# Mixture of experts: three-block groups of 360 columns instead of 384

## The chip, the cores and the metric

The kernel runs on one NeuronCore of a Trainium2 chip. Five engines work side by side, each through its own queue and joined by semaphores: TensorE (PE; PEld is its loading of the stationary operand), VectorE (DVE), ScalarE (ACT), GpSimd (POOL) and SyncE (SP), which here issues most of the DMAs. The metric is the device time of one execution in microseconds. Before the change it is 4406.39 us, the median of 3 runs (4405.1 to 4410.22).

## The reference

A block of attention is gated by a mixture of experts, both on the same normalised input:

```python
xn = _layernorm(x, axis=-1)                      # x: 4 x 1024 x 512, so 4096 tokens
s = _L0_attn_ref(xn, Wq, Wk, Wv, Wo)             # 16 heads, 4 key/value heads, causal
g = _silu(_L0_ffn_ref(xn, gate_w, w1, w2, w3))
x = x + s * g
# _L0_ffn_ref, 8 experts, two for each token:
topk_w, topk_idx = jax.lax.top_k(softmax(x_flat @ gate_w), 2)
topk_w = topk_w / jnp.sum(topk_w, axis=-1, keepdims=True)
h = ragged_dot(x_rep_sort, w1, group_sizes)      # 512 -> 1792, rows sorted by expert
h = silu(h) * ragged_dot(x_rep_sort, w3, group_sizes)
out_sort = ragged_dot(h, w2, group_sizes)        # 1792 -> 512
```

4096 tokens with two experts each are 8192 rows. How many an expert gets is known only when the router has run.

## The kernel before

Three stages follow one another. `stage_route` normalises the tokens, computes the router's logits and gives each of the 8192 rows a place. `stage_experts` computes the experts' products over these places, and `stage_attention` does the attention, gathers the two expert rows of each token and mixes them in.

**Places.** The places are blocks of 128. `slots` is a table of 128 lanes by 88 blocks that says which token stands in each place; an empty one points to a row of zeros. The table of places is computed on VectorE by a chain (`link`) in which every operation waits for the one before: `tot` and `inc` are counts of rows per expert and tile and their running sums, `nb` the number of blocks of an expert, `fours` and `threes` how many groups of four and of three blocks it is divided into, `base` the expert's first block, `first_slot` its first place, `t1` the place of each row. `posi` is then parted into block and lane, and sixteen comparisons build the table. After them the chain makes `group_expert` and `group_row`: for each group the expert and the first block. The other engines wait for the last of these (`slots_ready`) before the next stage begins.

**Groups.** `both_loops` runs two loops, first over all groups of four blocks (wide, 512 rows) and then over all groups of three (384 rows). In a group the weights of one expert are streamed in again. All of the 1792 hidden columns are done in MT = 14 steps of 128. Each product is made of three matmuls on high and low parts (`fp32r`): weights high x tokens high, low x high, high x low.

- `up(g, m)`: 2 matrices (w1 and w3) x 4 pieces of the 512 inputs x 3 = 24 matmuls. The stationary operand is a 128 x 128 piece of weights, the moving operand the group's tokens `xth` or `xtl`, 512 or 384 columns.
- ScalarE makes `gate` = silu of the first product, VectorE `h` = gate x second product, ScalarE `hth`, its high part, and VectorE `htl`, the rest. Between these both engines part the weights of two steps ahead into high and low (L801, L849): four pieces in even steps, two in odd ones.
- `down(g, m)`: for each block of the group 3 matmuls, the stationary operand a block of `hth` or `htl` (its columns are rows of tokens), the moving operand 512 columns of w2. They add up in one PSUM bank a block over all steps.

TensorE's queue is in the order up(0), up(1), down(0), up(2), down(1), ... up(13), down(12), then `turn_x` (the transposes of the next group's tokens), down(13). So between up(0) and up(1) there is nothing, and between all later ones a down. GpSimd gathers the next group's tokens as soon as this group's are turned. `keep_x` parts the turned tokens. At a group's end ScalarE and VectorE copy the PSUM banks to `yo`, and one DMA stores it. The weights' loads (SyncE) wait for the parting of what was in their buffer.

Of the kernel before, what the change touches and what calls it, by code (L numbers as in the profile page):

```python
# [105 lines left out]
def stage_route(nc, x, gate_w, sc):  # L106
# [9 lines left out]
    with ExitStack() as ctx:  # L116
# [46 lines left out]
        threes_i = sb("r_threes_i", [P, EXPERTS], I32)  # L163
# [249 lines left out]
        def _(dve):  # L413
# [101 lines left out]
            link(nc.vector.tensor_scalar(nb_i[:, :], nb[:, :], -1.0, float(2 * BLOCKS + 2 * BLOCKS % 4), ALU.mult,
                                         ALU.add))
            link(nc.vector.tensor_scalar(threes_i[:, :], nb_i[:, :], WIDE - 1, None, ALU.bitwise_and))
            link(nc.vector.tensor_copy(threes[:, :], threes_i[:, :]))
            link(nc.vector.scalar_tensor_tensor(out=fours[:, :], in0=threes[:, :], scalar=-3.0, in1=nb[:, :],
                                                op0=ALU.mult, op1=ALU.add))  # L520
            link(nc.vector.tensor_scalar(over[:, :], fours[:, :], 0.25, 0.0, ALU.mult, ALU.min))
            link(nc.vector.tensor_scalar(pairs[:, 0:EXPERTS], fours[:, :], 0.25, 0.0, ALU.mult, ALU.max))
# [12 lines left out]
            link(nc.vector.tensor_scalar(first_slot[:, :], base[:, :], float(P), None, ALU.mult))  # L535
# [3 lines left out]
                                         first_slot[:, :].unsqueeze(2).to_broadcast([P, EXPERTS, TILES]), ALU.add))  # L539
# [55 lines left out]
def stage_experts(nc, w1, w2, w3, wq, wk, wv, tables, sc, early):  # L595
# [8 lines left out]
    with ExitStack() as ctx:  # L604
# [140 lines left out]
        def _(pe):  # L745
# [12 lines left out]
            def up(g, m, n):  # L758
# [38 lines left out]
        def _(act):  # L797
# [12 lines left out]
            def body(g, blocks):  # L810
                n = blocks * P
# [29 lines left out]
        def _(dve):  # L841
# [825 lines left out]
```

## Time and profile before

| | |
|---|---|
| median of 3 runs | 4406.39 us (4405.1 to 4410.22) |
| profiled execution: its own time, its span | 4415.04 us, 4412.8 us |
| TensorE busy over the span | 4178.2 us (95%) |
| VectorE, ScalarE, GpSimd busy | 2436.8, 1885.0, 938.5 us |
| bytes read and written | 327.76 and 58.53 MB, 88 GB/s |

The expert stage lasts from about 159 us to 2131 us of the span, the router stage lies ahead of it and the attention behind it. Busy time is not the end of the matter for TensorE: matmuls are pipelined, and a matmul's printed duration is longer than the distance to the next one's start. Where it is asked how long a row of matmuls takes, the starts of the first and of the one behind the last are to be read.

### The profile page before, as it was taken

Reading aid. Unit: us, or ns where it says so; the run is one execution under the profiler, and the core shown is the slowest. Engines: PE = TensorE matmul, PEld = TensorE weight load, DVE = VectorE, ACT = ScalarE, POOL = GpSimd, SP = SyncE. Lnnn points to the kernel's source line nnn. Section 1 sums busy time; section 2 is a strip of 40 time slices with the busy share of each in tenths; the row PEclk is TensorE's granted clock in tenths of the full one; section 3 lists DMA queues with packets and bytes.
Section 4 is the critical chain, followed back from the end, with each engine's and each line's share of the span. In section 5 each row is a group of like instructions: output and inputs, shape, how many; then the busy total and the mean of one; then the engine's idle time right before and its main releaser. Section 6 shows DMA issues by size and latency. Waiting matters only on the chain.

```text
span 4412.8 us, 65129 instructions
## 1 busy us (share of the span) xinstructions
PE 4178.2 (95%) x21938; PEld 3599.2 (82%) x21938; DVE 2436.8 (55%) x4352; ACT 1885.0 (43%) x3872; POOL 938.5 (21%) x1315
## 2 busy tenths in 40 slices
PE   5699999999999999999899998999989999899997
PEld 4588888888889999999788887888878888787885
DVE  6544444434344444444566666666666666666566
ACT  2333333333334444434344455444554444544444
POOL 5200000000000000000232343333433333323333
PEclk8799999999999999999999999999999999999999
DMA  7653333333334444444300022000130002200002
GB/s 255 203 172 117 116 110 115 116 112 114 109 105 155 137 144 140 152 145 140 89 25 10 24 67 87 11 24 24 55 99 11 24 14 65 82 27 25 16 21 66
DMA packets 302638, 388.31 MB, mean 88 GB/s; under 512 B 14096, under 2 KB 205584, under 8 KB 302480
## 3 DMA queue, kind: packets, MB, share of 16 engines
q1 hardware_dynamic: 282080, 331.02, 23.5%
q0 software_dynamic: 11520, 37.76, 3.0%
q10 hardware_dynamic: 8880, 17.56, 1.0%
q8 instruction: 82, 1.34, 0.1%
q14 instruction: 76, 0.62, 0.0%
HBM read 327.76 MB, written 58.53 MB: 88 GB/s over the span
## 4 chain that ended last, share of the span: by engine, by line
PE 41%; issue 4%; DVE 3%; ACT 2%; DMA 1%; POOL 0%; DVEq 0%; ACTq 0%; POOLq 0%; SPq 0%
PE a_ps L1284 9%; PE a_po L1310 8%; PE a_pm L1234 7%; PE a_pm L1327 6%; PE a_ppt L1298 5%; PE a_pm L1249 3%; PE a_ps L1249 1%; PE a_ppt L1260 1%; PE a_ps L1287 1%; ACT a_wh L1430 1%; DVE a_nmax L1513 1%; DMA a_yg<-expert_out,a_idx 1%; DVE a_wl L1549 0%; ACT a_prob L1407 0%; DVE a_ptl L1525 0%
## 5 line engine op out<-in xcount | busy, mean ns | idle before, releaser
L767 PE MATMUL e_up<-e_xth,e_up_hi 128*128 128x512 f32 (+1 forms) x2128 | 775.1, 364 | 4.6 <-DVE e_xtl L856 4.6
L767 PE MATMUL e_up<-e_xtl,e_up_hi 128*128 128x512 f32 (+1 forms) x2128 | 775.0, 364 | 0.0
L767 PE MATMUL e_up<-e_xth,e_up_lo 128*128 128x512 f32 (+1 forms) x2128 | 774.3, 364 | 0.0
L863 DVE TENSOR_TENSOR e_h<-e_up,e_gate 128x512 f32<-128x512 f32 (+1 forms) x266 | 167.1, 628 | 1085.3 <-ACT e_gate L815 1085.3
L815 ACT ACTIVATE e_gate<-e_up 128x512 f32<-128x512 f32 (+1 forms) x266 | 145.7, 548 | 1150.3 <-PE e_up L767 1150.3
L1162 POOL TENSOR_SCALAR a_prob<-a_prob,a_recip 128x896 f32<-128x896 f32 (+7 forms) x512 | 395.7, 785 | 972.9 <-DVE a_recip L1518 972.0
L1525 DVE TENSOR_TENSOR a_ptl<-a_ppt,a_pth 128x512 fp32r<-128x512 f32 x576 | 386.2, 686 | 330.2 <-ACT a_pth L1417 330.2
L1417 ACT ACTIVATE a_pth<-a_ppt 128x512 fp32r<-128x512 f32 x576 | 331.1, 596 | 530.8 <-PE a_ppt L1298 530.8
L1407 ACT ACTIVATE a_prob<-a_ps,a_nmax 128x896 f32<-128x896 f32 (+7 forms) x512 | 379.2, 742 | 294.6 <-DVE a_nmax L1513 294.5
L767 PEld LDWEIGHTS e_up<-e_xth,e_up_hi 128*128 128x128 f32 x2128 | 400.1, 188 | 54.0 <-issue 5.0
L767 PEld LDWEIGHTS e_up<-e_xth,e_up_lo 128*128 128x128 f32 x2128 | 400.0, 188 | 48.4
L767 PEld LDWEIGHTS e_up<-e_xtl,e_up_hi 128*128 128x128 f32 x2128 | 399.8, 188 | 43.8
L1513 DVE TENSOR_REDUCE a_nmax<-a_ps 128x1 f32<-128x896 f32 (+7 forms) x512 | 375.5, 751 | 43.2 <-PE a_ps L1287 37.0
L730 POOL COPY e_idx<-slots 128x4 int32 x20 | 4.0, 201 | 1786.0 <-PE e_up L754 1785.2
L779 PE MATMUL e_py<-e_down_hi,e_hth 128*128 128x512 f32 x938 | 367.9, 392 | 1.1
L779 PE MATMUL e_py<-e_down_hi,e_htl 128*128 128x512 f32 x938 | 367.7, 392 | 0.0
L779 PE MATMUL e_py<-e_down_lo,e_hth 128*128 128x512 f32 x938 | 367.1, 391 | 0.0
L1298 PE MATMUL a_ppt<-a_ident,a_prob 128*128 128x128 f32 x2304 | 331.1, 275 | 16.8 <-issue 15.1
L849 DVE TENSOR_TENSOR e_up_lo<-e_raw,e_up_hi 128x512 fp32r<-128x512 f32 x540 | 336.7, 685 | 11.6 <-ACT e_up_hi L801 11.4
L1284 PE MATMUL a_ps<-a_kth,a_qth 128*128 128x512 f32 (+3 forms) x768 | 282.8, 368 | 47.1 <-DVE a_ktl L1535 46.9
L1298 PEld LDWEIGHTS a_ppt<-a_ident,a_prob 128*128 128x128 f32 x2304 | 272.0, 141 | 65.2 <-issue 16.2
L801 ACT ACTIVATE e_up_hi<-e_raw 128x512 fp32r<-128x512 f32 x540 | 295.0, 622 | 17.4 <-DMA e_raw<-in_L_ffn_w 17.4
(245 smaller groups left out, 8520.7 us busy)
## 6 DMA issues: line engine op xcount, KB each, us to landing
e_raw<-in_L_ffn_w SPq DMA_DIRECT2D x405, 512.0 KB, 3.8
a_raw<-in_L_attn_Wq SPq DMA_DIRECT2D x16, 1024.0 KB, 5.2
a_raw<-in_L_attn_Wo SPq DMA_DIRECT2D x16, 1024.0 KB, 5.4
expert_out<-e_yo ACTq DMA_DIRECT2D x10, 1024.0 KB, 6.1
r_xin<-in_L_attn_x SPq DMA_DIRECT2D x8, 1024.0 KB, 7.6
xn_rows<-r_xn SPq DMA_DIRECT2D x8, 1024.0 KB, 5.1
xt_hi<-r_xth SPq DMA_DIRECT2D x8, 1024.0 KB, 12.8
xt_lo<-r_xtl SPq DMA_DIRECT2D x8, 1024.0 KB, 13.2
```

Source lines behind the costliest of these rows:

```text
L767: last = nc.tensor.matmul(p_up[m % 2][k][:, 0:n], ws[:, m % ROOM, k, d, :], xs[:, d, 0:n], start=(i == 0), stop=(i == 3 * DC - 1))
L779: last = nc.tensor.matmul(p_y[b][:, :], hs[m % 2][:, b * P:(b + 1) * P], ws[:, m % ROOM, :], start=(m == 0 and i == 0), stop=(m == MT - 1 ...
L849: nc.vector.tensor_tensor(place(up_lo, down_lo, k, m), halves(k, n), place(up_hi, down_hi, k, m).bitcast(F32), ALU.subtract).then_inc(lo_d ...
L1162: nc.gpsimd.tensor_scalar(a, a, recip[i % 2][:, h:h + 1], 1.0, ALU.mult, ALU.mult).then_inc(normed, 1)
L1234: last = nc.tensor.matmul(p_m[:, :], a[:, d, t], w[:, d, 0:GROUP * HD], start=(d == 0 and n == 0), stop=(d == DC - 1 and n == 2))
L1284: last = nc.tensor.matmul(dst[:, a:b], q[:, h, :], k[:, a:b], start=(n == 0), stop=(n == 2 and not diagonal))
L1298: last = nc.tensor.transpose(p_pt[r % 2][:, h * P:(h + 1) * P], prob[i % 2][:, h, k * P:(k + 1) * P], ident[:, :])
L1310: last = nc.tensor.matmul(p_o[:, :], v[:, k, :], p[n % 2][:, :], start=(k == 0 and m == 0), stop=(k == i and m == 2))
L1407: nc.scalar.activation(prob[i % 2][:, h, 0:n], p_s[h % 2][:, 0:n], ACT.Exp, bias=nmax[i % 2][:, h:h + 1], accum_out=total[i % 2][:, h:h + ...
L1417: nc.scalar.activation(pth[n % 2][:, :], p_pt[r % 2][:, :], ACT.Copy).then_inc(p_hi, 1)
L1513: nc.vector.tensor_reduce(nmax[i % 2][:, h:h + 1], p_s[h % 2][:, 0:(i + 1) * P], AX_X, ALU.max, negate=True).then_inc(maxed, 1)
L1525: nc.vector.tensor_tensor(ptl[n % 2][:, :], p_pt[r % 2][:, :], pth[n % 2][:, :].bitcast(F32), ALU.subtract).then_inc(p_lo, 1)
```

## The change

An expert's rows are divided into groups of 512 and of 360. A three-block group still has three blocks of 128 places and still gathers, turns, parts and stores 384 rows. But only the first 120 places of each block hold tokens, and the products work on these: the moving operand of `up` is 3 x 120 columns out of 3 x 128, everything between `up` and `down` is 360 wide and packed, and the stationary operand of `down` is 120 columns.

The diff, cut to its core:

```diff
+LOW = 120
+LOW_GROUP = (WIDE - 1) * LOW
+LOW_PART, LOW_SHIFT = 69906, 23
...
-            link(nc.vector.tensor_scalar(nb_i[:, :], inc[:, TILES - 1:EXPERTS * TILES:TILES], float(P - 1), None,
+            link(nc.vector.tensor_scalar(nb_i[:, :], inc[:, TILES - 1:EXPERTS * TILES:TILES], float(WIDE * P - 1), None,
                                          ALU.add))
...
+            link(nc.vector.tensor_scalar(threes[:, :], nb[:, :], float(LOW_GROUP), None, ALU.is_lt))
+            for b in (2, 3):
+                link(nc.vector.scalar_tensor_tensor(out=threes[:, :], in0=nb[:, :],
+                                                    scalar=float(b * LOW_GROUP - (b - 1) * WIDE * P), in1=threes[:, :],
+                                                    op0=ALU.is_lt, op1=ALU.add))
...
-            link(nc.vector.tensor_scalar(first_slot[:, :], base[:, :], float(P), None, ALU.mult))
+            link(nc.vector.tensor_tensor(first_slot[:, :], base[:, :], fours[:, :], ALU.add))
+            link(nc.vector.tensor_scalar(first_slot[:, :], first_slot[:, :], float(P), None, ALU.mult))
+            link(nc.vector.tensor_scalar(over[:, :], fours[:, :], float(-P), None, ALU.mult))
...
             link(nc.vector.tensor_tensor(te(t1), te(pcnt[:, 0:TE]), et(inc), ALU.add))
+            link(nc.vector.tensor_scalar(iota_i[:, :], t1[:, :], 0.0, float(LOW_PART), ALU.max, ALU.mult))
+            link(nc.vector.tensor_scalar(iota_i[:, :], iota_i[:, :], LOW_SHIFT, None, ALU.logical_shift_right))
+            link(nc.vector.scalar_tensor_tensor(out=t1[:, :], in0=iota_i[:, :], scalar=float(P - LOW), in1=t1[:, :],
+                                                op0=ALU.mult, op1=ALU.add))
+            link(nc.vector.tensor_tensor(te(t1), te(t1),
+                                         first_slot[:, :].unsqueeze(1).to_broadcast([P, TILES, EXPERTS]), ALU.add))
...
+        def rows_of(blocks):
+            return P if blocks == WIDE else LOW
...
-                            last = nc.tensor.matmul(p_up[m % 2][k][:, 0:n], ws[:, m % ROOM, k, d, :], xs[:, d, 0:n],
+                            last = nc.tensor.matmul(p_up[m % 2][k][:, 0:n], ws[:, m % ROOM, k, d, :], xs[:, d, 0:blocks * P].rearrange("p (b t) -> p b t", t=P)[:, :, 0:q],
...
-                        last = nc.tensor.matmul(p_y[b][:, :], hs[m % 2][:, b * P:(b + 1) * P], ws[:, m % ROOM, :],
+                        last = nc.tensor.matmul(p_y[b][0:q, :], hs[m % 2][:, b * q:(b + 1) * q], ws[:, m % ROOM, :],
...
-                    last = nc.scalar.activation(yo[:, b, :], p_y[b][:, :], ACT.Copy)
+                    last = nc.scalar.activation(yo[0:q, b, :], p_y[b][0:q, :], ACT.Copy)
```

In ScalarE's and VectorE's loops `n = blocks * P` becomes `n = blocks * q` with `q = rows_of(blocks)`, so gate, h, hth and htl are 360 wide too.

VectorE's queue in the router, from `nb_i` up to the second write of `pairs`, before:

```order
L509 TENSOR_SCALAR r_nb_i<-r_inc 128x8
L511 TENSOR_SCALAR r_nb_j<-r_nb_i 128x8
L512 CAST r_nb<-r_nb_j 128x8
L515 TENSOR_SCALAR r_nb_i<-r_nb 128x8
L517 TENSOR_SCALAR r_threes_i<-r_nb_i 128x8
L518 CAST r_threes<-r_threes_i 128x8
L519 SCALAR_TENSOR_TENSOR r_fours<-r_threes,r_nb 128x8
L521 TENSOR_SCALAR r_over<-r_fours 128x8
L522 TENSOR_SCALAR r_pairs<-r_fours 128x8
L523 TENSOR_TENSOR r_pairs<-r_threes,r_over 128x8
```

and after:

```order
L514 TENSOR_SCALAR r_nb_i<-r_inc 128x8
L516 TENSOR_SCALAR r_nb_j<-r_nb_i 128x8
L518 CAST r_fours<-r_nb_j 128x8
L519 TENSOR_SCALAR r_nb_j<-r_nb_i 128x8
L520 CAST r_nb<-r_nb_j 128x8
L521 TENSOR_SCALAR r_threes<-r_nb 128x8
L523 SCALAR_TENSOR_TENSOR r_threes<-r_nb,r_threes 128x8 x2
L526 TENSOR_TENSOR r_fours<-r_fours,r_threes 128x8
L527 TENSOR_SCALAR r_over<-r_fours 128x8
L528 TENSOR_SCALAR r_pairs<-r_fours 128x8
L529 TENSOR_TENSOR r_pairs<-r_threes,r_over 128x8
```

Where the number of blocks was taken first and parted into threes and fours, the rest over 512 is now compared with three bounds; from `nb_i` to `pairs` these are 12 operations where there were 10.

VectorE's queue further on, from `first_slot` to the product with the one-hot tables, before:

```order
L535 TENSOR_SCALAR r_first_slot<-r_base 128x8
L536 TENSOR_TENSOR r_inc<-r_inc,r_tot 128x256
L537 TENSOR_TENSOR r_inc<-r_inc,r_first_slot 128x256
L540 TENSOR_TENSOR r_t<-r_pcnt,r_inc 128x256
L542 TENSOR_TENSOR r_t<-r_one,r_t 128x256
```

and after:

```order
L541 TENSOR_TENSOR r_first_slot<-r_base,r_fours 128x8
L542 TENSOR_SCALAR r_first_slot<-r_first_slot 128x8
L543 TENSOR_SCALAR r_over<-r_fours 128x8
L544 TENSOR_TENSOR r_inc<-r_inc,r_tot 128x256
L545 TENSOR_TENSOR r_inc<-r_inc,r_over 128x256
L550 TENSOR_TENSOR r_t<-r_pcnt,r_inc 128x256
L551 TENSOR_SCALAR r_iota_i<-r_t 128x256
L552 TENSOR_SCALAR r_iota_i<-r_iota_i 128x256
L553 SCALAR_TENSOR_TENSOR r_t<-r_iota_i,r_t 128x256
L555 TENSOR_TENSOR r_t<-r_t,r_first_slot 128x256
L558 TENSOR_TENSOR r_t<-r_one,r_t 128x256
```

Two operations on 8 columns and four on 256 columns stand there that did not; the order of the rest is the same.

TensorE's queue in the three-block loop, the end of up(1) and the beginning of down(0) (names as in the code, the shape is that of the result), before:

```order
L767 MATMUL e_up_1<-e_xtl,e_up_hi 128x384
L776 ISA
L779 MATMUL e_py<-e_down_hi,e_hth 128x512
L779 MATMUL e_py<-e_down_lo,e_hth 128x512
L779 MATMUL e_py<-e_down_hi,e_htl 128x512
```

and after:

```order
L788 MATMUL e_up_1<-e_xtl,e_up_hi 128x360
L798 ISA
L801 MATMUL e_py<-e_down_hi,e_hth 120x512
L801 MATMUL e_py<-e_down_lo,e_hth 120x512
L801 MATMUL e_py<-e_down_hi,e_htl 120x512
```

No instruction of TensorE is added, removed or moved; the shapes differ.

## Rows read from the trace of the kernel before

**Rows 1.** Windows, expert stage: busy of PE, PEld, DVE, ACT, POOL; clock; DMA; GB/s.
```profile
159.00:2131.00 1972.00, 1965.20 (x9466) 1715.42 (x9466) 858.27 (x1435) 752.94 (x1453) 73.83 (x93) 1.00 0.41 130
```

**Rows 2.** Groups by form, up matmuls: count, busy us, mean ns, idle.
```profile
L767 PE MATMUL e_up<-e_xth,e_up_hi 128*128 128x512 f32 x1120 | 436.8, 390 | 4.6 <-DVE e_xtl L856 4.6
...
L767 PE MATMUL e_up<-e_xth,e_up_hi 128*128 128x384 f32 x1008 | 338.3, 336 | 0.0
```

**Rows 3.** Timeline of PE (start, length, what): transposes, two three-block groups.
```profile
2032.53 1.47 PE L754 MATMUL e_up<-e_ident,e_xg 128*128 128x128 f32 x12
...
2121.89 1.47 PE L754 MATMUL e_up<-e_ident,e_xg 128*128 128x128 f32 x12
```

**Rows 4.** Timeline of PE, three-block step: first up, down, next up.
```profile
2090.56 0.33 PE L767 MATMUL e_up<-e_xth,e_up_hi 128*128 128x384 f32 x1
...
2094.75 0.39 PE L779 MATMUL e_py<-e_down_hi,e_hth 128*128 128x512 f32 x1
...
2096.83 0.33 PE L767 MATMUL e_up<-e_xth,e_up_hi 128*128 128x384 f32 x1
```

**Rows 5.** Timeline of PE, wide step: first up, first down.
```profile
1002.65 0.39 PE L767 MATMUL e_up<-e_xth,e_up_hi 128*128 128x512 f32 x1
...
1008.09 0.39 PE L779 MATMUL e_py<-e_down_hi,e_hth 128*128 128x512 f32 x1
```

**Rows 6.** Timeline of PE, attention: first and last of eleven with 256 columns.
```profile
2220.85 0.28 PE L1249 MATMUL a_pm<-a_wl,a_xth 128*128 128x256 f32 x1
...
2222.03 0.28 PE L1249 MATMUL a_pm<-a_wh,a_xtl 128*128 128x256 f32 x1
```

**Rows 7.** Groups by form, the loads ahead of the down matmuls.
```profile
L779 PEld LDWEIGHTS e_py<-e_down_hi,e_hth 128*128 128x128 f32 x938 | 176.3, 188 | 36.5 <-issue 4.0
```

**Rows 8.** Timeline, steps 0 and 1 of a three-block group.
```profile
2040.28 0.49 ACT L815 ACTIVATE e_gate<-e_up 128x384 f32<-128x384 f32 x1 [3.01 <-PE e_up L767]
...
2041.33 2.50 DVE L849 TENSOR_TENSOR e_up_lo<-e_raw,e_up_hi 128x512 fp32r<-128x512 f32 x4
...
2043.74 0.55 DVE L869 TENSOR_TENSOR e_htl<-e_h,e_hth 128x384 fp32r<-128x384 f32 x1
...
2044.07 0.34 PE L767 MATMUL e_up<-e_xtl,e_up_hi 128*128 128x384 f32 x1
...
2044.54 0.49 PE L779 MATMUL e_py<-e_down_hi,e_hth 128*128 128x512 f32 x1
```

**Rows 9.** Groups by form, the product e_h at both widths.
```profile
L863 DVE TENSOR_TENSOR e_h<-e_up,e_gate 128x512 f32<-128x512 f32 x140 | 96.9, 692 | 675.5 <-ACT e_gate L815 675.5
...
L863 DVE TENSOR_TENSOR e_h<-e_up,e_gate 128x384 f32<-128x384 f32 x126 | 70.2, 558 | 409.7 <-ACT e_gate L815 409.7
```

**Rows 10.** Timeline, the boundary of two three-block groups.
```profile
2032.90 0.55 DVE L869 TENSOR_TENSOR e_htl<-e_h,e_hth 128x384 fp32r<-128x384 f32 x1
...
2033.58 1.95 DVE L856 TENSOR_TENSOR e_xtl<-e_up,e_xth 128x384 fp32r<-128x384 f32 x4
...
2033.75 0.48 PE L779 MATMUL e_py<-e_down_hi,e_hth 128*128 128x512 f32 x1
...
2035.92 0.34 PE L767 MATMUL e_up<-e_xth,e_up_hi 128*128 128x384 f32 x1
```

**Rows 11.** Groups by form, a rotary product that reads runs of 64.
```profile
L1493 DVE TENSOR_TENSOR a_rs<-a_pm,a_rot 128x512 f32<-128x512 f32 x128 | 87.1, 681 | 0.0
```

**Rows 12.** Timeline of DVE, the router's chain.
```profile
102.58 0.17 DVE L535 TENSOR_SCALAR r_first_slot<-r_base 128x8 f32<-128x8 f32 x1
102.78 0.42 DVE L536 TENSOR_TENSOR r_inc<-r_inc,r_tot 128x256 f32<-128x256 f32 x1
103.25 0.42 DVE L537 TENSOR_TENSOR r_inc<-r_inc,r_first_slot 128x256 f32<-128x256 f32 x1
103.70 0.58 DVE L540 TENSOR_TENSOR r_t<-r_pcnt,r_inc 128x256 f32<-128x256 f32 x1
```

**Rows 13.** Waits of SyncE's queue, router: us, times, longest.
```profile
SPq L269 <- DVE group_row L592: 11.4, 1, 11.4
```

More of the change, by code:

```diff
@@ L162, in stage_route @@
         nb = sb("r_nb", [P, EXPERTS])
-        threes_i = sb("r_threes_i", [P, EXPERTS], I32)
         fours = sb("r_fours", [P, EXPERTS])
@@ L512, in _ @@
+            link(nc.vector.tensor_copy(fours[:, :], nb_j[:, :]))
+            link(nc.vector.tensor_scalar(nb_j[:, :], nb_i[:, :], WIDE * P - 1, None, ALU.bitwise_and))
             link(nc.vector.tensor_copy(nb[:, :], nb_j[:, :]))
[L515 to L517 removed]
@@ L518, in _ @@
[L518 to L522, printed above, removed]
+            link(nc.vector.tensor_scalar(threes[:, :], nb[:, :], float(LOW_GROUP), None, ALU.is_lt))
@@ new lines, in _ @@
+            for b in (2, 3):
+                link(nc.vector.scalar_tensor_tensor(out=threes[:, :], in0=nb[:, :],
+                                                    scalar=float(b * LOW_GROUP - (b - 1) * WIDE * P), in1=threes[:, :],
+                                                    op0=ALU.is_lt, op1=ALU.add))
+            link(nc.vector.tensor_tensor(fours[:, :], fours[:, :], threes[:, :], ALU.subtract))
+            link(nc.vector.tensor_scalar(over[:, :], fours[:, :], 1.0, 0.0, ALU.mult, ALU.min))
@@ L523, in _ @@
+            link(nc.vector.tensor_scalar(pairs[:, 0:EXPERTS], fours[:, :], 1.0, 0.0, ALU.mult, ALU.max))
             link(nc.vector.tensor_tensor(pairs[:, EXPERTS + 1:PAIRS - 1], threes[:, :], over[:, :], ALU.add))
@@ L538, in _ @@
                                          inc[:, :].rearrange("p (e t) -> p e t", t=TILES),
-                                         first_slot[:, :].unsqueeze(2).to_broadcast([P, EXPERTS, TILES]), ALU.add))
+                                         over[:, :].unsqueeze(2).to_broadcast([P, EXPERTS, TILES]), ALU.add))
             link(nc.vector.tensor_tensor(te(t1), te(pcnt[:, 0:TE]), et(inc), ALU.add))
+            link(nc.vector.tensor_scalar(iota_i[:, :], t1[:, :], 0.0, float(LOW_PART), ALU.max, ALU.mult))
[4 more added lines that the diff above has]
+                                         first_slot[:, :].unsqueeze(1).to_broadcast([P, TILES, EXPERTS]), ALU.add))
             for k, one in enumerate((one1, one2)):
@@ L756, in turn_x, with up @@
                     last.then_inc(x_turned, 1)
-            def up(g, m, n):
+            def up(g, m, blocks):
+                q = rows_of(blocks)
+                n = blocks * q
                 if m >= 2:
@@ L772, in down @@
             def down(g, m, blocks):
+                q = rows_of(blocks)
                 pe.wait_ge(lo_done[2], MT * g + m + 1)
@@ L786, in body @@
                 for m in range(MT):
-                    up(g, m, blocks * P)
+                    up(g, m, blocks)
                     if m:
@@ L810, in body @@
             def body(g, blocks):
-                n = blocks * P
+                q = rows_of(blocks)
+                n = blocks * q
                 row = row_of(act, g)
@@ L828, in body @@
                 act.wait_ge(zero_stored, 16 * CHUNKS)
-                nc.scalar.dma_start(sc.y[bass.ds(row * P, n), :].rearrange("(b p) d -> p b d", p=P),
+                nc.scalar.dma_start(sc.y[bass.ds(row * P, blocks * P), :].rearrange("(b p) d -> p b d", p=P),
                                     yo[:, 0:blocks, :]).then_inc(y_stored, 16)
@@ L859, in body @@
             def body(g, blocks):
-                n = blocks * P
+                q = rows_of(blocks)
+                n = blocks * q
                 for m in range(MT):
@@ L874, in body @@
                 for b in range(2, blocks):
-                    last = nc.vector.tensor_copy(yo[:, b, :], p_y[b][:, :])
+                    last = nc.vector.tensor_copy(yo[0:q, b, :], p_y[b][0:q, :])
                 last.then_inc(y_kept, 1)
```

3 lines of the change are left out of this document (2 added, 1 removed).

## The prediction

> **What bounds the kernel now.** I read the windows view first. Over the whole expert stage TensorE is busy 1965 of 1972 us at a granted clock of 1.00, its 2.4 GHz level, while VectorE has 858 us and ScalarE 753 us of work [rows 1]. So the stage is TensorE's queue, and what counts is the distance from the start of one matmul to the start of the next (the pitch), not the printed duration: the durations overlap (390 and 336 ns [rows 2]). The reader should see in the groups that the up matmuls come in two shapes, 1120 of each kind with 512 moving columns and 1008 with 384 [rows 2]. There are three kinds and 8 of each kind in a step, so that is 140 steps or 10 wide groups, and 126 steps or 9 three-block groups. Then the timeline, for pitches. Two turns of the tokens, one three-block group apart, stand 89.36 us from each other [rows 3]. Inside such a group 24 up matmuls take 4.19 us, a pitch of 174.6 ns, and the 9 down matmuls behind them 2.08 us, 231 ns each [rows 4]. In a wide group 24 up matmuls take 5.44 us, 226.7 ns each [rows 5]. Ten matmuls with 256 columns in the attention stage take 1.18 us, 118 ns each [rows 6].
>
> **Does the new division find the same groups?** Counting the reference's own router on its inputs gives 1058, 1011, 1002, 996, 1035, 1057, 1017 and 1016 rows per expert. The old rule makes 9 blocks of the three experts above 1024 (three groups of three) and 8 of the other five (two wide groups): 10 and 9, as the trace has it. The new rule tests 3 x 360 = 1080, which all three stay under, and gives the same 10 and 9. Nothing is gained or lost in the number of groups; only the size of the nine changes.
>
> **The up matmuls, 384 to 360 columns.** There are 9 x 14 x 24 = 3024. The price of a column comes from both sides: between 384 and 512 columns (226.7 - 174.6) / 128 = 0.407 ns, between 256 and 384 (174.6 - 118) / 128 = 0.442 ns. For 24 columns that is 9.8 to 10.6 ns; at 2.4 GHz one column a cycle makes it 10.0, which I take. The pitch becomes 164.6 ns, between shapes that the trace shows at 118 and 174.6, so no floor stands in the way. A loading of 128 stationary columns is printed with 188 ns [rows 7], yet matmuls 118 ns apart have one each, so that is latency and not spacing.
>
> **One step of the fourteen gives little.** The timeline about the second step of a three-block group shows the one place where TensorE already waits in a group. The last up matmul of step 1 starts at 2044.07 and the next could start at 2044.24, but the first down matmul starts at 2044.54, since e_htl of step 0 starts on VectorE at 2043.74, lasts 0.55 and is seen 0.25 us later [rows 8]. Step 0 is special because there is no down matmul between up 0 and up 1; elsewhere 9 of them (2.08 us) give the chain of ScalarE and VectorE more room. From the end of up 0 (gate starts at 2040.28) that chain takes 4.26 us. It holds four divisions of weights into high and low parts (2.50 us on VectorE) that the change does not shorten. Only e_gate, e_h and e_htl get narrower: e_h goes from 692 to 558 ns for 128 columns [rows 9], 25 ns for 24 of them, so three make 0.07 us. Hence in step 1 the 0.24 us off the matmuls is not saved; 0.07 is, and the wait grows from 0.30 to 0.47. Per group: 13 x 24 x 10.0 ns = 3.12, plus 0.07, is 3.19 us. Nine groups: 28.7 us. A group then lasts 86.2 us.
>
> **The boundary of two groups.** The down matmuls of the last step start at 2033.75, right behind 12 transposes, and e_htl is there at 2033.45 plus 0.25: covered, by only 0.05 us. The next group's first up matmul starts at 2035.92, with e_xtl done at 2035.53 plus 0.25: covered by 0.14 us [rows 3, 10]. All that lies there (9 down matmuls, 12 transposes, the parting of the tokens, still 384 wide) keeps its size and hangs on the end of the last up matmul, so both covers stay; if they were lost, each would cost under 0.2 us, under 2 us over nine groups. The gathers, the loads and the stores keep their bytes; 3.2 us less per group moves DMA's share from 0.41 of the stage [rows 1] by a few per cent.
>
> **The down matmuls.** Their number and 512 moving columns stay, 9 x 14 x 9 = 1134; their stationary operand is 120 columns instead of 128. I take no change. Below, they could fall to the wide groups' 226.7 ns, 1134 x 4.4 = 5.0 us faster. Above, a load that takes longer than the pitch of 231 would show; 128 columns already fit in 118 ns [rows 6]. The Trainium skill, "TensorE: Matmul & The Clock Gate", section "Weight-path perf modes", says that the fast way of loading weights is on only where there are exactly 128 of them and the type is not FP32; 120 would drop out of it. By that rule the load could take up to four times as long; that is a rival below.
>
> **The moving operand gets gaps.** The tokens stay in columns of 128 a block, so 360 columns are read as three runs of 120. No row shows TensorE reading such an operand. Nearest is VectorE's rotary product L1493, which reads 512 columns of PSUM as runs of 64 in swapped order in 681 ns [rows 11], where e_h reads 512 straight on in 692 [rows 9]; runs cost nothing there. Gaps can't make a read faster, so the lower end is 0. The upper end: a matmul has 226.7 - 512 / 2.4 = 13.4 ns beside its columns; if each new run cost that again, 26.8 ns. I take 0, as by the only row with runs.
>
> **The router's chain on VectorE.** It grows by four operations on 8 columns (12 for 10 up to the pairs, one each for the slot's base and the shift of ranks) and four on 256 columns (the division by 120). Every one waits for the one before, so each costs its start-to-start distance: 0.20 us, and 0.47 or 0.45, so 0.46 [rows 12]. 4 x 0.20 + 4 x 0.46 = 2.66 us. Nothing hides it: SyncE waits 11.4 us for group_row at the end of that chain [rows 13], its last wait of the router stage, and the experts' loads stand behind it. Bounds for the wide ones are 0.20 and the 0.58 of one that reads PSUM: 1.6 to 3.1 us in all.
>
> **Sum.** -28.7 + 2.7 = -26.0 us. The profiled execution took 4415.0 (span 4412.8), 8.6 above the median of the runs, 4406.4; its durations are used for a difference, so I set that off against each: 4389.0 for a profiled execution, 4380.4 us for the median.
>
> **Rivals.**
> Slower, the gaps: each matmul restarts its read twice, 26.8 ns x 3024 = 81 us, and the time is 4380.4 + 81 = 4461. It decides from 26.0 / 3024 = 8.6 ns a matmul. For it: nothing here shows such a read on TensorE. Against: VectorE's rows. 5%.
> Small gap cost: some 3 ns a matmul, 9 us, 4389. 8%.
> The matmul doesn't follow its columns below 384, because loads set the pitch: only the router's 2.7 us is left, 4409. For it: 188 ns of a load is more than 174.6. Against: 118 ns at 256 columns. 4%.
> The narrow load, slower: if 120 columns took four times the 118 ns, 472, each down matmul would take 241 more than 231; 1134 x 241 = 273 us, 4654. It decides from some 254 ns a load. Against: the type is four bytes wide, which that rule exempts, and then there is no fast way to lose. 2%.
> Forecast: 81%.
>
> **From this to the numbers.** A difference under 0.2% (8.8 us) can't be told from none here. The forecast and the small gap cost are faster (89%), the held pitch is the same (4%), the two others slower (7%). The range: below, 5.0 from the down matmuls, 1.7 from the steeper column price and the scatter of the runs (1.3 under the median) reach 4372; above, scatter (3.8) and the small gap cost reach 4391. That leaves out the held pitch and both slower cases.
>
> **What would show it.** Right: x1008 rows of 128x360 near 164.6 ns of pitch, turns 86.2 us apart, nine times; a wait of 0.47 us ahead of down 0 in step 1; down matmuls still 231 ns; the router's chain 2.7 us longer and the first wide group as long as before; an attention stage of unchanged length. Wrong: pitch at 174 (loads) or above (gaps); down matmuls above 235; another number of groups; or VectorE holding TensorE in other steps than that one.

## The result and the profile after

| | before | after |
|---|---|---|
| median of the runs beside each other | 4407.28 us (4405.1 to 4410.22, 4 runs) | 4379.69 us (4377.99 to 4380.3, 4 runs) |
| again, on another occasion | 4408.38 us (9 runs) | 4380.80 us (5 runs) |
| ratio | | 0.9934 (95% interval 0.9922 to 0.9946); again 0.9936 (0.9922 to 0.9949) |
| profiled execution: own time, span | 4415.04, 4412.8 us | 4377.99, 4376.2 us |

The change is 27.6 us faster, both times. The forecast was 4380.4 us in a range of 4372 to 4391, so the time came out as predicted, in part by luck. Two terms of the sum were mis-sized, both to the same side: a group saves 0.3 us more than forecast and the router's chain costs 0.3 us less, 2.9 us together, and the median shows only 1.6 of them. What a read with gaps costs turned out to have a less simple answer than the prediction's zero.

The profiled executions differ by more than the medians do (36.6 us of span), since before's lay 7.8 us above the median of the table and after's 1.7 us below. So the two are compared stretch by stretch. The page of the kernel after says of the whole:

```profile
span 4376.2 us, 65137 instructions
PE 4138.8 (95%) x21938; PEld 3553.4 (81%) x21938; DVE 2434.2 (56%) x4360; ACT 1879.8 (43%) x3872; POOL 938.2 (21%) x1315
```

TensorE has the same 21938 matmuls, VectorE eight instructions more. TensorE turns the first three-block group's tokens at the end of the last wide group, before and after:

```profile
1316.28 1.91 PE L754 MATMUL e_up<-e_ident,e_xg 128*128 128x128 f32 x16
```

```profile
1316.32 1.91 PE L773 MATMUL e_up<-e_ident,e_xg 128*128 128x128 f32 x16
```

From there to the last turn ([rows 3] has the one of before, the next view that of after), the nine three-block groups last 805.61 us before and 774.26 after: 31.35 less. Nine wide groups, from the turn at the end of the first to that at the end of the tenth, last 1044.1 us in every trace of this document. The first stretch, up to 1316.3 us, came out equal although a longer chain stands in it; on this see below. The last stretch, in the main the attention, is 2290.9 us before and 2285.6 after. No edit here touches it, and over the fourteen traces it takes from 2283.8 to 2290.9 us, so its 5.3 us are scatter and not the change's.

TensorE's timeline (start and length in us) at two neighbouring turns of the tokens, and at one step inside a three-block group: its first down matmul, the first of the next 24 up matmuls, the next down:

```profile
2004.70 1.47 PE L773 MATMUL e_up<-e_ident,e_xg 128*128 128x128 f32 x12
...
2090.58 1.47 PE L773 MATMUL e_up<-e_ident,e_xg 128*128 128x128 f32 x12
...
2070.51 0.39 PE L801 MATMUL e_py<-e_down_hi,e_hth 128*120 128x512 f32 x1
...
2072.58 0.33 PE L788 MATMUL e_up<-e_xth,e_up_hi 128*128 128x360 f32 x1
...
2076.51 0.39 PE L801 MATMUL e_py<-e_down_hi,e_hth 128*120 128x512 f32 x1
```

A group lasts 85.88 us where it lasted 89.36 [rows 3]: 3.48 us less, and nine times that is the 31.3 us. The 24 up matmuls take 3.93 us for 4.19, the 9 down matmuls 2.07 for 2.08 [rows 4]. The groups by form (count, busy us, mean ns) show the new shapes, 1008 of each kind, and the loading of 120 columns at 181 ns for 188 [rows 7]:

```profile
L788 PE MATMUL e_up<-e_xth,e_up_hi 128*128 128x360 f32 x1008 | 328.2, 326 | 0.0
...
L801 PEld LDWEIGHTS e_py<-e_down_hi,e_hth 128*120 128x120 f32 x378 | 68.5, 181 | 17.7 <-issue 5.5
```

The place where TensorE waits, steps 0 and 1 of a group (all engines, in order of start), answers to [rows 8]:

```profile
2012.20 0.47 ACT L838 ACTIVATE e_gate<-e_up 128x360 f32<-128x360 f32 x1 [2.78 <-PE e_up L788]
...
2013.23 2.50 DVE L872 TENSOR_TENSOR e_up_lo<-e_raw,e_up_hi 128x512 fp32r<-128x512 f32 x4
2015.64 0.53 DVE L893 TENSOR_TENSOR e_htl<-e_h,e_hth 128x360 fp32r<-128x360 f32 x1
2015.76 0.32 PE L788 MATMUL e_up<-e_xtl,e_up_hi 128*128 128x360 f32 x1
2016.41 0.48 PE L801 MATMUL e_py<-e_down_hi,e_hth 128*120 128x512 f32 x1 [0.33 <-DVE e_htl L893]
```

From gate to down 0 it is 4.21 us (4.26 before). The last up matmul starts 0.65 us ahead of down 0, a matmul takes 0.16 of that, so TensorE waits 0.49 us; 0.47 was expected. The part of the weights (2.50 us) is as long as it was.

The router's chain, VectorE's timeline over the four operations on 256 columns that were added and the one behind them, and SyncE's wait for the end of the chain (us, times, longest), which answer to [rows 12, 13]:

```profile
102.92 0.29 DVE L551 TENSOR_SCALAR r_iota_i<-r_t 128x256 int32<-128x256 f32 x1
103.25 0.29 DVE L552 TENSOR_SCALAR r_iota_i<-r_iota_i 128x256 int32<-128x256 int32 x1
103.58 0.42 DVE L553 SCALAR_TENSOR_TENSOR r_t<-r_iota_i,r_t 128x256 f32<-128x256 int32 x1
104.04 0.42 DVE L555 TENSOR_TENSOR r_t<-r_t,r_first_slot 128x256 f32<-128x256 f32 x1
104.50 0.42 DVE L558 TENSOR_TENSOR r_t<-r_one,r_t 128x256 f32<-128x256 f32 x1
```

```profile
SPq L271 <- DVE group_row L608: 13.8, 1, 13.8
```

Four wide ones take 104.50 - 102.92 = 1.58 us, four narrow ones 0.8: the chain is 2.4 us longer. The other traces agree: from the first `nb_i` to the end of `group_row` it takes 38.4 us in both traces with the old chain and 40.7 or 40.8 in the twelve with the new one. SyncE's wait grows from 11.4 to 13.8 here, but that is a looser measure, 12.2 to 13.9 with the new chain. In the trace after, the chain also began earlier, at 96.31 us for 98.50 (from 95.2 to 98.5 over all traces), which hides its 2.4 us in the first stretch. The sum from the trace is -31.3 + 2.4 = -28.9 us against a measured -27.6, within the scatter of the runs (5.1 us among before's four).

### The profile page after: what moved, and what is told of

It reads as the page before. It is cut to its first block, busy times and chain, and to the rows that moved or that the text cites. A ratio compares the mean times of both kernels' runs of the same rounds, so it can differ in the third digit from the quotient of the medians.

```text
span 4376.2 us, 65137 instructions
## 1 busy us (share of the span) xinstructions
PE 4138.8 (95%) x21938; PEld 3553.4 (81%) x21938; DVE 2434.2 (56%) x4360; ACT 1879.8 (43%) x3872; POOL 938.2 (21%) x1315
## 4 chain that ended last, share of the span: by engine, by line
PE 41%; DVE 4%; issue 4%; ACT 2%; DMA 1%; POOL 0%; DVEq 0%; ACTq 0%; POOLq 0%; SPq 0%
PE a_ps L1308 9%; PE a_po L1334 8%; PE a_pm L1258 7%; PE a_pm L1351 6%; PE a_ppt L1322 5%; PE a_pm L1273 3%; PE a_ps L1273 1%; PE a_ppt L1284 1%; PE a_ps L1311 1%; DMA a_yg<-expert_out,a_idx 1%; DVE a_nmax L1537 1%; ACT a_wh L1454 1%; DVE a_wl L1573 0%; DVE a_ptl L1549 0%; DVE a_yg L1594 0%
## 5 line engine op out<-in xcount | busy, mean ns | idle before, releaser
L788 PE MATMUL e_up<-e_xth,e_up_hi 128*128 128x512 f32 (+1 forms) x2128 | 764.9, 359 | 4.7 <-DVE e_xtl L879 4.7
L788 PE MATMUL e_up<-e_xtl,e_up_hi 128*128 128x512 f32 (+1 forms) x2128 | 763.6, 359 | 0.0
L788 PE MATMUL e_up<-e_xth,e_up_lo 128*128 128x512 f32 (+1 forms) x2128 | 763.6, 359 | 0.0
L801 PE MATMUL e_py<-e_down_hi,e_hth 128*128 128x512 f32 (+1 forms) x938 | 369.2, 394 | 2.9 <-DVE e_htl L893 2.9
L801 PE MATMUL e_py<-e_down_hi,e_htl 128*128 128x512 f32 (+1 forms) x938 | 366.7, 391 | 0.0
L801 PE MATMUL e_py<-e_down_lo,e_hth 128*128 128x512 f32 (+1 forms) x938 | 365.5, 390 | 0.0
```

Source lines behind the costliest of these rows:

```text
L801: last = nc.tensor.matmul(p_y[b][0:q, :], hs[m % 2][:, b * q:(b + 1) * q], ws[:, m % ROOM, :], start=(m == 0 and i == 0), stop=(m == MT - ...
```

## The experiments

Pitches in what follows are differences of starts in the traces. "Settled" is the mean over the 7th to the 22nd up matmul of a step, over the seven last three-block groups. 512 columns read straight on settle at 226.7 ns and 384 at 173.3; both are the number of columns / 2.4 plus 13.3 ns, and this line serves below as a yardstick.

### The division alone

```diff
         def rows_of(blocks):
-            return P if blocks == WIDE else LOW
+            return P
```

> The change's division into 512s and 360s alone; the products of a three-block group still work on all 3 x 128 columns and lanes (the eight empty lanes of each block are zeros). Theory: the router's chain grows by 2.4 us (its eight new operations took that in the changed kernel's trace) and nothing else moves; groups stay 89.4 us, time 2.4 us above the kernel before, inside the noise of about 3 us. Rival (the division itself pays or costs elsewhere, by the other placing of rows): groups change length, or the attention stage's gathers do, and the time is more than 4 us off.

Measured: 4412.91 us (10 runs) for 4409.70 before (19 runs), ratio 1.0006 (0.9996 to 1.0016). Two turns of the tokens:

```profile
2034.13 1.47 PE L773 MATMUL e_up<-e_ident,e_xg 128*128 128x128 f32 x12
...
2123.49 1.47 PE L773 MATMUL e_up<-e_ident,e_xg 128*128 128x128 f32 x12
```

89.36 us, to the hundredth what it was before [rows 3]. So the other placing changes nothing in a group, and the division costs what its operations take, 2.4 us; the 3.2 measured agree with that, though the interval holds no change too. All of the gain is in the narrower products.

### The same columns read straight on

```diff
-  xs[:, d, 0:blocks * P].rearrange("p (b t) -> p b t", t=P)[:, :, 0:q],
+  xs[:, d, 0:n],
```

> The changed kernel, but the moving operand of a three-block group's up matmuls is the first 360 columns read straight on instead of three runs of 120 (so the products are of the wrong rows there). Theory (runs cost nothing): pitch 163.7 ns and groups of 85.9 us as in the changed kernel, same time. Rival (each new run costs): pitch shorter by two restarts; if a restart cost 1 ns, 6 us less in all.

Measured: 4382.11 us (4 runs), 27.6 below before, as the change. Groups:

```profile
2005.50 1.47 PE L773 MATMUL e_up<-e_ident,e_xg 128*128 128x128 f32 x12
...
2091.73 1.47 PE L773 MATMUL e_up<-e_ident,e_xg 128*128 128x128 f32 x12
```

86.23 us, longer than the 85.88 with gaps; the settled pitch is 164.4 ns for 163.3. Three runs of 120 cost nothing against one of 360 here; each step's 24 up matmuls are even 29 ns quicker with the gaps. But in steps 0 to 2 of this kernel's first two three-block groups the same straight read settled at 160.0 ns, and at 164.4 from there on. Against 160.0 the gaps would cost 3.3 ns.

### Loading 128 columns for the down matmuls

```diff
-  nc.tensor.matmul(p_y[b][0:q, :], hs[m % 2][:, b * q:(b + 1) * q], ws[:, m % ROOM, :],
+  nc.tensor.matmul(p_y[b][:, :], hs[m % 2][:, b * q:b * q + P], ws[:, m % ROOM, :],
```

> The changed kernel, but each down matmul of a three-block group loads 128 stationary columns (120 and the next 8) and writes 128 lanes, of which 120 are kept as before. Theory (the narrow load is hidden either way): down matmuls 229 to 231 ns apart, groups 85.9 us, same time. Rival (part of the saving, some 0.3 us a group more than 24 columns at 0.417 ns are worth, comes from the narrower load or the fewer output lanes): groups 86.2 us, 2.7 us slower in all.

Measured: 4380.29 us (4 runs), 29.4 below before. Groups:

```profile
2004.10 1.47 PE L773 MATMUL e_up<-e_ident,e_xg 128*128 128x128 f32 x12
...
2090.00 1.47 PE L773 MATMUL e_up<-e_ident,e_xg 128*128 128x128 f32 x12
```

85.90 us. Whether 120 or 128 columns are loaded makes no difference: 7 ns less of a load that is hidden. The rival of the slow narrow load is out, and the extra gain of the change isn't from here.

### Twelve runs of 30

```diff
+  xs[:, d, 0:3 * P].rearrange("p (b t) -> p b t", t=32)[:, :, 0:30]
```

> The changed kernel, but the 360 moving columns are read as twelve runs of 30 out of 32 instead of three runs of 120 out of 128 (so the products are of the wrong rows there). Theory: same pitch of 163.7 ns, groups 85.9 us. Rival (a run costs something small that three of them hide in the noise): nine more restarts, so at 1 ns each 9 ns a matmul, 3 us a group, 27 us in all.

Measured: 4400.39 us (10 runs), ratio 0.9978: two thirds of the gain are gone. Groups:

```profile
2025.28 1.47 PE L773 MATMUL e_up<-e_ident,e_xg 128*128 128x128 f32 x12
...
2113.71 1.47 PE L773 MATMUL e_up<-e_ident,e_xg 128*128 128x128 f32 x12
```

88.43 us; settled pitch 171.1 ns for the same 360 columns. So gaps can cost TensorE time, 7.8 ns a matmul here, and the prediction's zero holds for this pattern and not for every one. Whether the number of runs or their length does it, the next ones ask.

### Nine runs of 40

```diff
+  xs[:, d, 0:9 * 44].rearrange("p (b t) -> p b t", t=44)[:, :, 0:40]
```

> The changed kernel, but the 360 moving columns are read as nine runs of 40 out of 44, each of whole lines of four columns (so the products are of the wrong rows there). Twelve runs of 30 cost 7.7 ns more a matmul than three of 120. Theory A (each new run costs, about 0.85 ns): 6 more runs than three, 168.4 ns. Theory B (the cost is the half line at the end of a run of 30): 163.3 ns, as with three runs.

Measured: 4385.65 us (1 run). Groups:

```profile
2008.68 1.47 PE L773 MATMUL e_up<-e_ident,e_xg 128*128 128x128 f32 x12
...
2095.15 1.47 PE L773 MATMUL e_up<-e_ident,e_xg 128*128 128x128 f32 x12
```

86.47 us, settled pitch 163.9 ns: nine runs cost 0.6 ns more than three. Theory A (every new run costs, 168.4) falls: the number of runs alone does not decide. Theory B's 163.3 is 0.6 off. Most of the 0.59 us by which the group is longer than the change's lies elsewhere, in the down matmuls, 234.0 ns apart for 230.4; why they are slower behind this read is open.

### Blocks of 118 places

```diff
-LOW = 120
+LOW = 118
-LOW_PART, LOW_SHIFT = 69906, 23
+LOW_PART, LOW_SHIFT = 71090, 23
```

> The changed kernel with blocks of 118 places, 354 moving columns (3 x 354 = 1062 still holds the 1058 rows of the largest expert, so again 10 and 9 groups). Theory A (columns alone): settled pitch 163.3 - 6 x 0.417 = 160.8 ns, groups 85.1 us, 7.3 us less in all than the changed kernel. Theory B (a run is read in whole lines of four columns, so 118 costs as 120): pitch and groups unchanged, 163.3 ns and 85.9 us.

Measured: 4383.56 us (5 runs), 27.4 below before; the changed kernel was 27.6 below. Groups:

```profile
2004.29 1.47 PE L773 MATMUL e_up<-e_ident,e_xg 128*128 128x128 f32 x12
...
2090.22 1.47 PE L773 MATMUL e_up<-e_ident,e_xg 128*128 128x128 f32 x12
```

85.93 us, settled pitch 163.3 ns in steps 2 to 13. Six columns less save nothing there. That is theory B's number, and theory A's 7.3 us are not there. But the same read has a second pitch: in steps 0 and 1 of four of the nine groups it settles at 160.0 ns, below theory A's 160.8. Two up matmuls ten apart in step 1 of one group, and of the next:

```profile
1840.83 0.33 PE L788 MATMUL e_up<-e_xth,e_up_hi 128*128 128x354 f32 x1
...
1842.46 0.33 PE L788 MATMUL e_up<-e_xth,e_up_lo 128*128 128x354 f32 x1
```

```profile
1926.65 0.32 PE L788 MATMUL e_up<-e_xth,e_up_hi 128*128 128x354 f32 x1
...
1928.25 0.32 PE L788 MATMUL e_up<-e_xth,e_up_lo 128*128 128x354 f32 x1
```

163 ns a matmul, and 160. So the number and the length of the runs don't settle the pitch by themselves, and theory B's reason is not shown by its number.

### Blocks of 124 places

The same edit with 124 and 67651.

> The changed kernel with blocks of 124 places, 372 moving columns, 31 whole lines of four a run. Both theories: settled pitch 155.0 + 13.3 = 168.3 ns. What it tells is the rest of the saving: before the change the first six up matmuls of a step took 26 ns more than settled ones, with 360 columns 6 ns. If that start-up loss comes with the length of a matmul, it stands somewhere between at 372, groups 87.5 to 87.7 us; if it is bound to reading without gaps, it is gone, 87.4 us.

Measured: 4407.36 us (10 runs), ratio 0.9992 (0.9983 to 1.0002): no gain that can be told. Groups:

```profile
2025.31 1.47 PE L773 MATMUL e_up<-e_ident,e_xg 128*128 128x128 f32 x12
...
2113.83 1.47 PE L773 MATMUL e_up<-e_ident,e_xg 128*128 128x128 f32 x12
```

88.52 us, settled pitch 171.1 ns where both theories had 168.3. So lines of four don't explain it either: 124 is 31 of them. The 12 columns that this kernel drops save 2.2 ns, what 5 are worth at 1 / 2.4 = 0.417 ns. The start-up loss that was asked for is not there, 1 ns or less in six matmuls. The next probe reads 372 columns straight on and finds 170.0, so by that pitch 1.1 of the 2.8 ns in excess come of the gaps.

### A pattern of reads for each step

```diff
+READS = [(3, 120, 128), (3, 120, 128), (3, 116, 128), (3, 112, 128), (1, 372, 372), (1, 360, 360), (3, 122, 128),
+         (3, 126, 128), (12, 30, 32), (12, 28, 32), (12, 24, 32), (6, 60, 64), (4, 90, 96), (1, 354, 354)]
```

with (runs, length, distance) for the moving operand of step m.

> A probe, its span means nothing: the changed kernel, but in three-block groups the up matmuls of each of the 14 steps read another pattern (columns a run / runs): steps 0, 1: 120 x 3; 2: 116 x 3; 3: 112 x 3; 4: 372 straight; 5: 360 straight; 6: 122 x 3; 7: 126 x 3; 8: 30 x 12; 9: 28 x 12; 10: 24 x 12; 11: 60 x 6; 12: 90 x 4; 13: 354 straight. Products there are incomplete. Numbers are settled pitches. Theory A (a run whose length is no multiple of 8 costs 0.83 ns, two columns): 116: 160.8; 112: 153.3; 122: 168.3; 126: 173.3; 30: 171; 28: 161; 24: 133.3; 60: 168.3; 90: 166.6; 360 straight 163.3. Theory B (runs are read in whole lines of 8 columns): 116: 163.3; 112: 153.3; 122 and 126: 173.3; 28: 173; 24: 133.3; 60: 173.3; 90: 173.3. Rival (the total alone decides, by chance of phase): 116: 158.3; 122: 165.8; 126: 170.8; 60 and 90: 163.3.

Settled pitch in ns, beside columns / 2.4 + 13.3:

| step | columns | runs | measured | columns / 2.4 + 13.3 | more |
|---|---|---|---|---|---|
| 0, 1 | 360 | 3 x 120 | 163.3 | 163.3 | 0.0 |
| 5 | 360 | 1 | 164.4 | 163.3 | 1.1 |
| 11 | 360 | 6 x 60 | 165.4 | 163.3 | 2.1 |
| 12 | 360 | 4 x 90 | 169.0 | 163.3 | 5.7 |
| 8 | 360 | 12 x 30 | 171.1 | 163.3 | 7.8 |
| 2 | 348 | 3 x 116 | 159.7 | 158.3 | 1.4 |
| 3 | 336 | 3 x 112 | 153.4 | 153.3 | 0.1 |
| 9 | 336 | 12 x 28 | 156.7 | 153.3 | 3.4 |
| 10 | 288 | 12 x 24 | 131.1 | 133.3 | -2.2 |
| 6 | 366 | 3 x 122 | 166.7 | 165.8 | 0.9 |
| 7 | 378 | 3 x 126 | 173.5 | 170.8 | 2.7 |
| 4 | 372 | 1 | 170.0 | 168.3 | 1.7 |
| 13 | 354 | 1 | 160.0 | 160.8 | -0.8 |

No theory has all of it. Theory A is right on 112, 126 and 30, and wrong on 28 (161 expected), 60 (168.3), 122 (168.3), 24 (133.3) and 90 (166.6). Theory B is wrong on 116, 122, 60, 28, 24 and 90. And the total alone doesn't decide, as the five rows with 360 columns show. In this table the runs whose length is a multiple of 8 (120, 112, 24, and 40 above, with 0.6) stand at the yardstick or under it, and the others 0.3 to 1.4 ns a run above. That is a pattern and not a rule that is shown: straight reads, without any gap, leave the yardstick by 1.7 ns here and by 3.3 both ways in the next probe, and 3 x 118 stood 2.5 above it or 0.8 under it in one kernel. A cost of gaps beyond that spread is shown for 12 x 30 and 4 x 90, 6.7 and 4.6 ns above the slower pitch of 360 straight columns. Why is open.

### Lengths for each step

```diff
+UP_COLS = [384, 384, 384, 376, 368, 360, 352, 392, 400, 416, 384, 384, 384, 360]
+DOWN_COLS = [512, 512, 512, 512, 512, 512, 512, 512, 512, 384, 256, 496, 360, 512]
```

for the three-block groups of the kernel before, all read straight on. Between up m and up m + 1 stands down m - 1.

> A probe, its span means nothing: the kernel before, but in three-block groups each step's up matmuls have another number of moving columns, read straight on (steps 0 to 13: 384, 384, 384, 376, 368, 360, 352, 392, 400, 416, 384, 384, 384, 360), and the down matmuls of steps 9 to 12 have 384, 256, 496 and 360 instead of 512. Products are incomplete there. It asks where the 26 ns come from by which the first six up matmuls of a step are late at 384 columns. Theory A (they come of the change from down matmuls with 512 columns, 231 ns apart, to short ones, of any length under 512): all of 352 to 416 show 20 to 30 ns in the first six, and none where the down matmuls ahead have 384 too (step 11). Theory B (a matter of the phase of one length): only 384, or only lengths near it, show them.

Why it was asked: the change saves more a matmul than 24 columns at 2.4 GHz. The kernel before shows where, in TensorE's timeline behind the step's first up matmul [rows 4]:

```profile
2090.73 0.34 PE L767 MATMUL e_up<-e_xth,e_up_lo 128*128 128x384 f32 x1
2090.91 0.34 PE L767 MATMUL e_up<-e_xtl,e_up_hi 128*128 128x384 f32 x1
2091.08 0.35 PE L767 MATMUL e_up<-e_xth,e_up_hi 128*128 128x384 f32 x1
2091.27 0.34 PE L767 MATMUL e_up<-e_xth,e_up_lo 128*128 128x384 f32 x1
2091.45 0.34 PE L767 MATMUL e_up<-e_xtl,e_up_hi 128*128 128x384 f32 x1
2091.63 0.33 PE L767 MATMUL e_up<-e_xth,e_up_hi 128*128 128x384 f32 x1
2091.80 0.33 PE L767 MATMUL e_up<-e_xth,e_up_lo 128*128 128x384 f32 x1
```

The starts stand 0.18, 0.17, 0.19, 0.18, 0.18 and then 0.17 us apart. Over all of steps 2 to 13 the six first pitches are 171, 175, 177, 185, 176 and 182 ns, the settled ones 173.3: 26 ns lost at the start of every step. In the changed kernel it is 7 ns.

Measured in the probe: behind down matmuls with 512 columns the start-up loss is 26 ns at 384 (steps 2 and 10), and -8 at 376, 0 at 368, 1 at 360, -6 at 352, -2 at 392, 6 at 400, 1 at 416. Behind down matmuls with 384 columns, step 11, it is 0, as TensorE's timeline shows (the last down and three up matmuls, every 0.17 or 0.18 us, with 0.17 the settled one):

```profile
2077.92 0.33 PE L783 MATMUL e_py<-e_down_hi,e_htl 128*128 128x384 f32 x1
2078.10 0.33 PE L771 MATMUL e_up<-e_xth,e_up_hi 128*128 128x384 f32 x1
2078.27 0.33 PE L771 MATMUL e_up<-e_xth,e_up_lo 128*128 128x384 f32 x1
2078.44 0.33 PE L771 MATMUL e_up<-e_xtl,e_up_hi 128*128 128x384 f32 x1
```

Behind 256 columns, step 12, it is 7 ns. That speaks for theory B: among straight reads behind 512 the loss is peculiar to 384 columns, and the seven other lengths tried don't have it. Reads with gaps can have one too: in the probe before this one, some 18 ns at 3 x 122, 12 at 3 x 112 and 13 at 12 x 30. The settled pitches of this probe are 161.4 (352), 160.0 (360), 166.7 (368), 173.3 (376), 173.3 (384), 177.3 (392), 180.0 (400) and 186.7 (416). All but two are whole multiples of 6.67 ns, 16 cycles at 2.4 GHz, and 376 columns take as long as 384. And 360 straight columns took 160.0 here in step 5, with nine down matmuls of 226.6 ns behind them:

```profile
2041.32 0.32 PE L771 MATMUL e_up<-e_xth,e_up_hi 128*128 128x360 f32 x1
2041.48 0.32 PE L771 MATMUL e_up<-e_xth,e_up_lo 128*128 128x360 f32 x1
2041.64 0.32 PE L771 MATMUL e_up<-e_xtl,e_up_hi 128*128 128x360 f32 x1
```

but 164.5 in step 13 of the same kernel, and 164.4 when read straight on in the changed one. One shape settles into more than one pitch, as 3 x 118 did.

### Parting h ahead of the weights in step 0

```diff
                     later, c, kinds = split_plan(m)
-                    for k in kinds:
-                        split(c, k, CHUNKS * g + CHUNKS * later + c)
+                    if m:
+                        for k in kinds:
+                            split(c, k, CHUNKS * g + CHUNKS * later + c)
...
+                    if not m:
+                        for k in kinds:
+                            split(c, k, CHUNKS * g + CHUNKS * later + c)
```

> The changed kernel, but in step 0 of every group ScalarE and VectorE part h into hth and htl ahead of the four parts of the weights instead of behind them. Theory (in step 1 TensorE waits for that chain, 0.48 us in each three-block group, and the change made this wait 0.2 us longer): down 0 starts right behind up 1, groups 85.4 us instead of 85.9, wide groups as before, 4.3 us less in all than the changed kernel (4379.7 by its runs, so about 4375.4; some 30 us below the kernel before of the same chip). Rival (the weights parted later are late themselves, or the wait belongs to something else): groups of 85.9 us or longer.

Measured: 4379.64 us (5 runs), ratio 0.9927 (0.9913 to 0.9941), 31.3 below before. That interval overlaps the change's, so both ran once more on one chip.

> The changed kernel as it is, on the same chip as the next. Groups of 85.9 us, the median 27 to 31 us below the kernel before.

> The kernel with h parted ahead of the weights in step 0, once more, beside the changed kernel. Its groups were 85.3 us for 85.9, 5.4 us over nine groups. If that reaches the end, its median is 4 to 6 us under that of the changed kernel of the same chip; if the attention stage gives it back, they are equal.

Measured: the change 4380.80 us (4380.75 to 4381.42), h first 4376.81 us (4375.69 to 4378.01), five runs each. The two ranges don't overlap: 4.0 us faster, and 31.6 below the kernel before of that chip. Its turns, TensorE's end of step 1, and VectorE in between:

```profile
2000.38 1.47 PE L773 MATMUL e_up<-e_ident,e_xg 128*128 128x128 f32 x12
...
2085.68 1.47 PE L773 MATMUL e_up<-e_ident,e_xg 128*128 128x128 f32 x12
...
2011.44 0.33 PE L788 MATMUL e_up<-e_xtl,e_up_hi 128*128 128x360 f32 x1
2011.61 0.39 PE L801 MATMUL e_py<-e_down_hi,e_hth 128*120 128x512 f32 x1
```

```profile
2009.49 0.53 DVE L898 TENSOR_TENSOR e_htl<-e_h,e_hth 128x360 fp32r<-128x360 f32 x1 [0.57 <-ACT e_hth L844]
2010.01 2.50 DVE L876 TENSOR_TENSOR e_up_lo<-e_raw,e_up_hi 128x512 fp32r<-128x512 f32 x4
```

Down 0 starts 0.17 us behind the last up matmul, without a wait, and a group lasts 85.30 us. Nine times 0.58 is 5.2 us, of which 4.0 are seen at the end, in the expected 4 to 6. The wait was where the prediction put it.

## Why the prediction was right, and which of its steps missed

- **Bound.** TensorE's queue, and the pitch as its measure: right. The division alone left the time within its interval of no change, the narrower products gave the gain, and everything measured in a group is a sum of pitches.
- **The same groups.** 10 wide and 9 of three, as counted.
- **Up matmuls.** The settled pitch fell from 173.3 to 163.3 ns: 10.0, as taken. The mechanism, fewer columns and so shorter pitches, is right; that the price of 0.417 ns a column gave just this size is in part luck. By that price 8 columns fewer are worth 3.3 ns, and 376 saved nothing; 12 are worth 5.0, and 3 x 124 saved 2.2; 24 gave 10.0 in three runs and 8.9 or 13.3 read straight on. What was mis-sized is the step that took the mean pitch of 24 matmuls (174.6) for a settled one. 26 ns of start-up in each step were in it, of which the change keeps 7. 12 steps of 19 ns in nine groups are 2.1 us more than forecast. The down matmuls behind them went from 231.2 to 230.5 ns, 0.7 us in all. A group lost 3.48 us instead of 3.19, so the term was -31.3 and not -28.7. The two slopes given for a column (0.407 and 0.442 ns) were both bent by it. One reads the pitch of settled matmuls and the start-up apart.
- **Step 1.** Right in place and size: 0.49 us of wait for 0.47, and its removal was worth 4.0 us in the runs.
- **The boundary of two groups.** Covers stayed. From a turn of the tokens to the next group's first up matmul it is 3.38 or 3.39 us, where before it was 3.38 to 3.42. That the group's saving is made up of the steps alone says so too (13 x 24 x 10.0 ns = 3.12, start-ups 0.23, down matmuls 0.07, step 1 some 0.06: 3.48).
- **Stationary operand.** No change from 120 columns, and none from loading 128 again. The rule of the Trainium skill, "TensorE: Matmul & The Clock Gate", section "Weight-path perf modes", that fast loading asks for exactly 128 and a type other than FP32, costs nothing here: the trace shows 181 ns for 188 and the same pitches. The factor of four behind the rival is what the same section names as theory for fp8; for fp32 it names no win.
- **Gaps.** Zero was right for three runs of 120, but not for the reasons given. VectorE's read of 64-column runs doesn't carry over: TensorE lost 7.8 ns a matmul to runs of 30. And the lower end, that gaps can't make a read faster, did not hold: 163.3 ns with them for 164.4 without, while against the straight read's other pitch of 160.0 they cost 3.3. Had the blocks been 124, the same reasoning would have promised some 11 us (5.0 ns x 312 x 9, less the router's chain), and the kernel gained 3.6, with an interval that reaches down to no gain at all. There the price of a column failed more than the zero did: 372 columns took 170.0 ns straight on and 171.1 with gaps, for 168.3 by the sum. The slower rival's price (13.4 ns a restart) was seven times the worst seen (5.7 ns for the three restarts of 4 x 90).
- **The router's chain.** 2.4 us for 2.66: the two operations with one tensor operand in SBUF took 0.33 us apart, not 0.46. (The terms as written, 4 x 0.20 + 4 x 0.46, add up to 2.64.) The Trainium skill, "VectorE: DVE Perf Modes", section "The perf-mode tier table", has such operations, on fp32 in SBUF, at twice the pace of those with two tensors. The trace agrees, for operands that are partly int32, of four bytes too: 0.29 us for 0.42, of which 0.17 is what an operation on 8 columns takes [rows 12], so 0.12 for 0.25.

Two terms missed, both to the slow side: the up matmuls with their groups (-31.3 us for -28.7) and the router's chain (+2.4 for +2.7). The sum from the trace is -28.9 where the forecast took -26.0. The measured -27.6 and -27.6 lie between the two, and the runs span 5.1 us before and 2.3 after, so the median doesn't tell which is nearer; the traces do. The time came within 0.7 us of the forecast because, beside this, the median of the kernel before rose by 0.9 us with its fourth run. Of the other signs that were named, the wide groups kept their length, and the attention stage did as far as its scatter lets one say.

## What to carry to other kernels

Where TensorE's queue is the bound, read starts and not durations, and read settled matmuls apart from the first ones behind a change of length. Fewer moving columns pay by steps and not column by column, so measure the length you mean to use: here 376 cost as much as 384, 354 in three runs mostly as much as 360, and 372 in three runs gained a quarter of what 360 did. Even a measured pitch can be one of two that the same read settles into. A chain of two other engines that is hidden by TensorE's work loses its cover as that work gets shorter, so look for the one step with the least of it, and turn its order round there.

## What the runs showed that was not expected

- In the lengths probe, straight reads settle at pitches on a grid of 6.67 ns: 160.0 for 360, 166.7 for 368, 173.3 for 376 and for 384, 180.0 for 400, 186.7 for 416 columns; 392 (177.3) and 352 (161.4) lie between two values, and so do 372 (170.0) and 360 (164.4) in the changed kernel.
- The same 360 straight columns settled at 160.0 ns in some steps and at 164.4 or 164.5 in others, and 3 x 118 at 160.0 or 163.3, within one execution of one kernel. If the lower one could be had throughout, with the 226.6 ns of the down matmuls beside it, 12 steps of 0.12 us in nine groups would be some 13 us more (an estimate from 3.84 + 2.04 for 3.93 + 2.07 us). What decides between them was not tried.
- 384 columns right behind 512 lose 26 ns in their first six matmuls, behind 384 nothing and behind 256 7 ns. The seven other lengths from 352 to 416 lose at most 6 ns. Why is open.
- Gaps in the moving operand cost TensorE 6.7 ns a matmul at 12 x 30 and 4.6 at 4 x 90, against the slower pitch of 360 columns straight on, and nothing that can be told from the spread of straight reads at 3 x 120, 3 x 112, 9 x 40 and 12 x 24. The rule behind it is open.
